# A recommendation tower on one core: block rows on two queues, another order of table pieces, and VectorE's late one-hots by a compare that also sums

### What is the reference?

```python
# ids: 2048 x 32; each of 32 tables has 1000, 1250, 12500 or 125000 rows of 64 floats
e = jnp.stack([tbl_f[ids[:, f]] for f in range(32)], axis=1)   # 2048 x 32 x 64
s = jnp.sum(e, axis=-1)                                        # 2048 x 32
z = s[:, ROW] * s[:, COL]                                      # all 496 pairs of fields
h = jnp.concatenate([z, dense_ctx], axis=1)                    # 512 columns
h = jnp.maximum(h @ W_top1 + b_top1, 0.0)                      # 512 x 512
h = jnp.maximum(h @ W_top2 + b_top2, 0.0)                      # 512 x 256
y = h @ W_top3                                                 # 256 x 1
```

### Which lines change?

The block rows of tiles 0 and 1 are issued three by SyncE and three by ScalarE, with a semaphore for each half, and before pack 2; those of tiles 2 and 3 follow ScalarE's one-hots one by one; the stores of the block numbers come after the block rows of tile 4. Packs 2 and 3 are issued after the stores of the row numbers, packs 4 and 5 after their first load back. W2, W3 and some loads of numbers change places. The lookups of tile 0 stand after distances 3, 8 and 13 instead of 7, 9 and 11. VectorE sums the first scanned piece of table t + 1 in iteration t, ahead of the pair products, and in iteration 0 builds tile 1's scanned one-hots before it sums pieces. TensorE in iteration 0 runs the second layer's first half before the scanned lookup. VectorE's one-hots of tiles 5 to 7 (L549, and L559 for t of 5 and more) are made with a second operation, an addition with `accum_out`, which writes the sum of each partition to a tile `matches` that nothing reads. The rest rewrites conditions that have the same value as before with these sizes.

```diff
@@ -97,6 +98,16 @@
 
 
 LOOK_AT = order_of_looks()
+
+
+def scan_onehots(t):
+
+    return SCAN_PIECES * sum(SCANNED_IN[u] > 0 for u in range(t + 1))
+
+
+def scan_arrivals(t):
+
+    return 16 * sum(SCANNED_IN[u] > 0 for u in range(t % 2, t + 1, 2))
 
 
 def gather_arrivals(t, g):
@@ -216,6 +227,7 @@
         scan_parts = sb("scan_parts", [P, SCANS, SCAN_PIECES, PARTS, SCAN_ROWS], bf16)
         scan_all = sb("scan_all", [P, 2, 2, SCAN_TB], fp16)
         scan_onehot = sb("scan_onehot", [P, 2, SCAN_PIECES, SCAN_TB], bf16)
+        matches = sb("matches", [P, TILES, SCAN_PIECES + 1], fp32)
         scan_picked = sb("scan_picked", [PARTS * SCAN_ROWS, 2, SCAN_TB], bf16)
 
         index = sb("index", [P, CHUNKS, NG], i32)
@@ -265,7 +277,7 @@
         bias_split = sem("bias_split")
         onehot_built = sem("onehot_built")
         parts_found = sem("parts_found")
-        block_rows_in = [sem(f"block_rows_in{pair}") for pair in range((MEASURED + 1) // 2)]
+        block_rows_in = [[sem(f"block_rows_in{pair}{half}") for half in range(2)] for pair in range((MEASURED + 1) // 2)]
         distance_in = sem("distance_in")
         distances_in_psum = sem("distances_in_psum")
         distances_found = sem("distances_found")
@@ -301,21 +313,17 @@
 
             return 64 * half + 32 * (pair % 2)
 
-        def load_block_rows(eng, pair):
-
-            for half in range(2):
-                first = half * P // 2 + pair * PAIR_PARTITIONS
-                own = slice(first, first + PAIR_PARTITIONS)
-                for part in range(DISTANCE_ROWS):
-                    row = rows_of_pair(pair, half) + part
-                    eng.dma_start(block_rows[row:row + 1, :, :].rearrange("o b n -> o (b n)"), block_parts[own, part, :]
-                                  ).then_inc(block_rows_in[pair], 16)
-
-        def store_numbers(eng, dram, numbers, stored):
-
-            for half in range(2):
-                eng.dma_start(dram[:, half * HALF:(half + 1) * HALF], numbers[half * P // 2:(half + 1) * P // 2, :]
-                              ).then_inc(stored, 16)
+        def load_block_row(eng, pair, half, part):
+
+            first = half * P // 2 + pair * PAIR_PARTITIONS
+            row = rows_of_pair(pair, half) + part
+            eng.dma_start(block_rows[row:row + 1, :, :].rearrange("o b n -> o (b n)"),
+                          block_parts[first:first + PAIR_PARTITIONS, part, :]).then_inc(block_rows_in[pair][half], 16)
+
+        def store_numbers(eng, dram, numbers, half, stored):
+
+            eng.dma_start(dram[:, half * HALF:(half + 1) * HALF], numbers[half * P // 2:(half + 1) * P // 2, :]
+                          ).then_inc(stored, 16)
 
         def own_banks(t, half):
 
@@ -360,16 +368,18 @@
             sp.dma_start(index[:, :, :], ids_rows).then_inc(index_in, 16)
             load_pack(0)
             load_pack(1)
+            sp.wait_ge(parts_found, 3)
+            for part in range(DISTANCE_ROWS):
+                load_block_row(sp, 0, 0, part)
+            sp.wait_ge(blocks_found, 1)
+            store_numbers(sp, row_dram, row_small, 0, rows_stored)
+            store_numbers(sp, row_dram, row_small, 1, rows_stored)
             load_pack(2)
-            sp.wait_ge(parts_found, 3)
-            load_block_rows(sp, 0)
             load_pack(3)
-            sp.wait_ge(blocks_found, 1)
-            store_numbers(sp, row_dram, row_small, rows_stored)
+            sp.wait_ge(rows_stored, 32)
+            load_rows(0)
             load_pack(4)
             load_pack(5)
-            sp.wait_ge(rows_stored, 32)
-            load_rows(0)
             sp.dma_start(ones_sb[:, :], ones.bitcast(bf16)).then_inc(const_in, 16)
             load_dense(0)
             load_rows(1)
@@ -377,16 +387,16 @@
             sp.wait_ge(tables_split, 1)
             load_scanned(0, 0)
             load_scanned(0, 1)
-            sp.dma_start(W2_sb[:, :, :], W2.rearrange("(k p) n -> p k n", p=P)).then_inc(second_weights_in, 16)
             sp.wait_ge(scan_stored, 16)
             load_scan_numbers(1)
+            sp.dma_start(W2_sb[:, :, :], W2.rearrange("(k p) n -> p k n", p=P)).then_inc(second_weights_in, 16)
             sp.wait_ge(tables_split, 2)
             load_scanned(0, 2)
-            sp.dma_start(W3_sb[:, :], W3.broadcast_to([P, H2])).then_inc(third_weights_in, 16)
-            load_dense(1)
             sp.wait_ge(row_picked, LOOK_AT[0, 2] + 1)
             load_rows(2)
             load_scan_numbers(2)
+            load_dense(1)
+            sp.dma_start(W3_sb[:, :], W3.broadcast_to([P, H2])).then_inc(third_weights_in, 16)
             sp.wait_ge(tables_split, LOOKS)
             for k in range(SCAN_PIECES):
                 load_scanned(1, k)
@@ -399,7 +409,7 @@
                         sp.wait_ge(scan_summed, SCAN_PIECES * t + k + 1)
                         load_scanned(t + 2, k)
                 if t + 3 < TILES:
-                    sp.wait_ge(scan_onehot_built, SCAN_PIECES * (t + 1))
+                    sp.wait_ge(scan_onehot_built, scan_onehots(t + 1))
                     sp.wait_ge(row_picked, LOOK_AT[t + 1, LOOKS + scan_looks(t + 1) - 1] + 1)
                     load_scan_numbers(t + 3)
                 if t + 2 < SCANS:
@@ -485,33 +495,40 @@
             act.dma_start(b1_sb[:, :], b1).then_inc(first_bias_in, 16)
             act.wait_ge(ids_in, 16)
             act.activation(distance[:, 1, 0, 0:1], one_of_p, ACT.Square).then_inc(distances_found, 1)
-            act.wait_ge(blocks_found, 2)
-            store_numbers(act, block_dram, block_small, blocks_stored)
-            load_block_rows(act, 1)
+            act.wait_ge(parts_found, 3)
+            for part in range(DISTANCE_ROWS):
+                load_block_row(act, 0, 1, part)
             for q in range(PACKS):
                 onehot_pack(0, q)
-            act.wait_ge(blocks_found, 4)
-            act.dma_start(scan_dram.rearrange("s t n -> s (t n)").rearrange("s (p x) -> p s x", p=P),
-                          scan_small[:, :, :]).then_inc(scan_stored, 16)
+                load_block_row(act, 1, q // DISTANCE_ROWS, q % DISTANCE_ROWS)
             for n in range(PACKS, PACKS_TO[0]):
                 onehot_pack(n // PACKS, n % PACKS)
+                if n == PACKS:
+                    act.wait_ge(blocks_found, 4)
+                    act.dma_start(scan_dram.rearrange("s t n -> s (t n)").rearrange("s (p x) -> p s x", p=P),
+                                  scan_small[:, :, :]).then_inc(scan_stored, 16)
             act.wait_ge(distances_in_psum, 2 * PACKS)
-            load_block_rows(act, 2)
+            for half in range(2):
+                for part in range(DISTANCE_ROWS):
+                    load_block_row(act, 2, half, part)
+            for half in range(2):
+                store_numbers(act, block_dram, block_small, half, blocks_stored)
             copy_sums(0)
             copy_right(0, 0)
             copy_right(0, 1)
             act.wait_ge(first_bias_in, 16)
             for t in range(TILES):
                 prepare = t + 1 < TILES
-                if t in LATE:
+                stream = t + 1 < len(PACKS_TO)
+                if stream:
                     ahead = [(n // PACKS, n % PACKS) for n in range(PACKS_TO[t], PACKS_TO[t + 1])]
                 else:
                     ahead = [(t + 2, q) for q in range(DVE_PACKS[t + 2], PACKS)] if t + 2 < TILES else []
-                first = 2 if t in LATE else 1
+                first = 2 if stream else 1
                 for u, q in ahead[0:first]:
                     onehot_pack(u, q)
                 first_units(t, 0)
-                for u, q in ahead[first:] if t in LATE else ahead[1:2]:
+                for u, q in ahead[first:] if stream else ahead[1:2]:
                     onehot_pack(u, q)
                 if prepare and t not in LATE:
                     copy_sums(t + 1)
@@ -521,7 +538,7 @@
                 if prepare:
                     copy_right(t + 1, 0)
                     copy_right(t + 1, 1)
-                if t not in LATE:
+                if not stream:
                     for u, q in ahead[2:]:
                         onehot_pack(u, q)
 
@@ -548,16 +565,22 @@
                 dve.wait_ge(looked_up, LOOK_AT[t - DEEP, (DVE_PACKS[t] - 1) // 2] + 1)
                 dve.tensor_scalar(packs_of(onehot[:, t % DEEP, :, :].rearrange("p s n -> p (s n)"), 0, DVE_PACKS[t]),
                                   packs_of(block_all[:, b, :], 0, DVE_PACKS[t]),
-                                  block_of_p[0], None, ALU.is_equal).then_inc(onehot_built, 1)
+                                  block_of_p[0], 0.0, ALU.is_equal, ALU.add, accum_out=matches[:, t, SCAN_PIECES:]
+                                  ).then_inc(onehot_built, 1)
 
             def build_scan_onehot(t):
                 b, n = t % 2, SCANNED_IN[t] * TB
-                dve.wait_ge(scan_in[b], 16 * ((t + 1) // 2))
-                if t >= 3:
+                dve.wait_ge(scan_in[b], scan_arrivals(t))
```

(61 more changed lines are left out.)

### Where does the old version spend its time?

One profiled execution on the slowest core, in us unless ns is written; L12 is line 12 of the kernel. 1 busy time (PEld: TensorE's weight loads), 2 busy tenths in 40 slices (PEclk: granted clock), 3 DMA queues, 4 the chain that ended last, 5 costly groups with the idle time before them and its releaser, 6 DMA issues.

```text
span 176.4 us, 2505 instructions
## 1 busy us (share of the span) xinstructions
PE 139.7 (79%) x912; PEld 101.3 (57%) x912; DVE 115.6 (66%) x229; ACT 77.7 (44%) x106; POOL 112.0 (64%) x112
## 2 busy tenths in 40 slices
PE   0000566388991998988899889999999999999994
PEld 0000111155561765666568648787877878788883
DVE  4997299945897249993999865459638827543101
ACT  2100699521581023912296263557739655114120
POOL 2777777777777777777777877778779774000000
PEclk9999999999998799999999999999999999999999
DMA  5999999999999997337212542415510111000000
GB/s 192 416 338 218 350 347 268 282 346 330 279 350 347 397 342 249 120 113 270 57 23 73 159 154 64 122 34 160 191 29 15 27 33 22 0 4 0 0 0 2
DMA packets 12731, 29.64 MB, mean 168 GB/s; under 512 B 3824, under 2 KB 8048, under 8 KB 10928
## 3 DMA queue, kind: packets, MB, share of 16 engines
q1 hardware_dynamic: 7776, 25.37, 43.3%
q0 software_dynamic: 3456, 3.55, 8.6%
q10 hardware_dynamic: 1488, 0.58, 1.6%
HBM read 29.13 MB, written 0.13 MB: 166 GB/s over the span
## 4 chain that ended last, share of the span: by engine, by line
PE 55%; DVE 18%; DMA 18%; SPq 4%; issue 3%; ACT 1%; DVEq 0%
PE ps_others L874 14%; PE ps_h1b L856 12%; PE ps_h1a L856 11%; DMA rows<-in_tbl 11%; DMA rows<-in_small_tables 6%; DVE scan_sums L622 6%; PE ps_look L808 3%; PE ps_pairs L844 3%; PE ps_others L825 3%; PE ps_look L773 3%; DVE picked L570 2%; SPq L311 2%; SPq L353 2%; DMA number_and_count<-in_ids_slots 2%; DVE sums L664 1%
## 5 line engine op out<-in xcount | busy, mean ns | idle before, releaser
L435 POOL DMA_INDIRECT gathered<-in_tbl,index x108 | 111.8, 1035 | 35.6 <-issue 32.0
L856 PE MATMUL ps_h1a<-z,W_sb 128*128 128x256 f32 x128 | 33.3, 403 | 2.0 <-DVE z L616 1.4
L856 PE MATMUL ps_h1b<-z,W_sb 128*128 128x256 f32 x128 | 31.1, 387 | 0.0
L874 PE MATMUL ps_others<-W_sb,h 128*128 128x256 f32 x120 | 29.6, 391 | 0.0
L856 PEld LDWEIGHTS ps_h1a<-z,W_sb 128*128 128x128 f32 x128 | 24.3, 198 | 8.0 <-issue 3.9
L453 ACT ACTIVATE onehot<-ps_pairs,number_and_count 128x1024 bf16<-128x1024 f32 x15 | 16.9, 1126 | 25.0 <-PE ps_pairs L794 25.0
L856 PEld LDWEIGHTS ps_h1b<-z,W_sb 128*128 128x128 f32 x128 | 23.2, 190 | 4.5 <-issue 1.9
L874 PEld LDWEIGHTS ps_others<-W_sb,h 128*128 128x128 f32 x120 | 22.6, 198 | 3.0
L794 PE MATMUL ps_pairs<-block_rows,distance_sb 3*128 3x256 bf16 x60 | 7.6, 341 | 20.0 <-DMA block_rows<-block_parts 18.4
L570 DVE SCALAR_TENSOR_TENSOR picked<-row_all,number_and_count,ps_look 128x512 bf16<-128x512 uint8 x24 | 17.7, 742 | 8.6 <-PE ps_look L773 8.1
L622 DVE TENSOR_REDUCE scan_sums<-rows 128x33 f32<-128x2112 f32 x9 | 20.9, 2346 | 2.5 <-DMA rows<-in_tbl 2.5
(11 more groups left out here) (75 smaller groups left out, 148.7 us busy)
## 6 DMA issues: line engine op xcount, KB each, us to landing
rows<-in_tbl SPq DMA_DIRECT2D x9, 1056.0 KB, 17.3
rows<-in_small_tables SPq DMA_DIRECT2D x5, 1152.0 KB, 10.2
block_all<-block_dram SPq DMA_DIRECT2D x3, 768.0 KB, 5.2
scan_all<-scan_dram SPq DMA_DIRECT2D x5, 384.0 KB, 3.9
gathered<-in_tbl,index POOLq DMA_INDIRECT x108
row_all<-row_dram SPq DMA_DIRECT2D x8, 192.0 KB
W_sb<-in_W SPq DMA_DIRECT2D x1, 1024.0 KB, 16.4
rows<-in_small_tables SPq DMA_DIRECT2D x1, 832.0 KB, 14.1
```

The lines of the kernel that those rows point to most:

```text
L435: pool.indirect_dma_start(gathered[:, b, n, :], None, tables[GATHERED[f]], bass.IndirectOffsetOnAxis(index[:, t * TILE_CHUNKS + c, f:f + 1 ...
L856: last = pe.matmul(ps_h1[n // 2][:, n % 2 * TB:(n % 2 + 1) * TB], W1_sb[:, k, n * P:(n + 1) * P], z[:, b, k, :], start=(k == 0), stop=(k = ...
L874: last = pe.matmul(out_units, h1[:, k, c * P:(c + 1) * P], W2_sb[:, k, :], start=False, stop=(k == KT - 1))
```

### What were the times without the change?

| | |
|---|---|
| time, median of 3 runs | 179.8 us (179.5 to 180.37) |
| the profiled execution | 178.18 us, its span 176.4 us |
| PE (TensorE matmul) busy | 139.7 us, 79% |
| DVE (VectorE) busy | 115.6 us, 66% |
| POOL (GpSimd) busy | 112.0 us, 64% |
| ACT (ScalarE) busy | 77.7 us, 44% |
| DMA | 29.64 MB, mean 168 GB/s |
| chain that ended last | PE 55%, DVE 18%, DMA 18%, SP's queue 4% |

### What was expected?

The prediction took inputs to bound the kernel up to about 100 us, then TensorE without a gap. 179.8 - 7 + 6.3 = 179.1 us, stated as 178.6 because VectorE may absorb some; range 175.0 to 181.8.

### Did it help?

The edit cost 3.3% of the run time.

The changed kernel takes 185.06 us (184.2 to 187.03, 4 runs), the kernel before 179.65 us (177.31 to 180.37, 4 runs). The ratio, taken from the runs within 1.5% of the fastest of their kernel alone, is 1.0328, 95% interval 1.0274 to 1.0381. The changed kernel is slower by about 5.4 us, where 178.6 us was forecast with a range of 175.0 to 181.8.

The account below looks back on a forecast made before the run.

Parts of the forecast that it names:

- This term: Summing compare in late tiles: builds of 3.4 and 2.9 us delay pick and TensorE's second scanned lookup; 6.3 us in all.
- tile 5's one-hots: Iteration 2: the slower summing compare on these one-hots was to cost 1 us.
- the first part: Up to about 100 us, bound by inputs: earlier loads 5.5 to 6 us, a moved scanned sum 1 more; 7 us off.
- The lookups of tile 0: Start of kernel: first distances at about 12 us instead of 18.39, so these lookups end some 6 us earlier.
- The third scanned piece of tile 0: Summed behind tile 1's last gather, landing about 2 us after issue at 45.25; parts at about 53 us instead of 56.3.
- The second layer's half: Tile 0: 2.87 us and a bias product, formerly between lookup and transposed sums, now fill TensorE's wait.
- summing one scanned piece earlier: Moving one scanned sum of 2.35 us per tile into VectorE's idle time was to give 1 us.
- the hope that VectorE absorbs some of the compare: VectorE may absorb some of the 6.3 us cost, so the sum of 179.1 was stated as 178.6 us.
- The case named as the other side: Gathers hold tile 1 longer, the front gives only 4 us, the compare costs its full 6.5: 182.3 us; slower had chance 0.3.

Follow-up runs that it names:

- the nearest kernel of its own session: Changed kernel with the plain compare and pack 2 issued ahead of the wait and stores of the row numbers: 180.04 us, ratio 1.0029.

### Why was the prediction wrong?

**The main cause: the compare that also sums.** VectorE makes half of the one-hots of the small tables, and all those of the scanned ones, for tiles 5 to 7. With `accum_out` the compare of 3072 elements takes 3.41 us instead of 1.81, the three of 768 elements 2.9 us instead of 1.07. TensorE's lookups and gathered sums of the next tile wait behind them: tiles 4, 5 and 6 take 2.8, 2.6 and 0.5 us longer, 5.9 us in sum. With the plain compare put back and all else kept changed the kernel took 179.55 us instead of 185.06; with the summing compare as the only edit the old kernel went from 178.99 to 185.65 us. With each plain compare done twice and no sum the kernel took 183.58 us, so it is VectorE's time before the pick, not the accumulator, that TensorE waits for.

**This term was forecast right: 6.3 us, against 5.9 between the traces and 5.5 and 6.7 by the two pairs of times above.** The pace of about 1 ns per element, read off picks of 512 and 256 elements, gave 3.4 and 2.9 us, and that is what ran. The path was right too: build, then pick, then the second scanned lookup, in a part where TensorE has no gap. Inside the sum two pieces were off and cancelled. One more us was forecast for tile 5's one-hots, which are made beside the layers of tile 2. It didn't come, because behind the products VectorE waits for another lookup there anyway: from the first layer of tile 2 to that of tile 4 it is 34.7 us with either compare. And the lookups that need the one-hots themselves wait 0.47 us each in three tiles, which was overlooked. The Trainium skill, "VectorE: DVE Perf Modes", section "The perf-mode tier table", lists `tensor_scalar` from and to SBUF with modes of twice and four times the base pace. The trace agrees for the plain compare (3072 elements in 1.81 us); the table has no row for a compare that sums, and its 3.41 us for 3072 elements and 1.00 us for 768 are 1.05 ns per further element, about the pace of the picks.

**The step that failed: the first part was to gain 7 us, and gained nothing.** With the plain compare all the new orders together came out at 179.55 us against 178.99. The forecast had tile 1 ready about 6 us earlier and 1 us from moving a sum. But the first-layer matmuls that wait for tile 1's last products start at 69.26 us instead of 67.06, 2.2 us later. Three readings were wrong.

*The lookups of tile 0 were to end 6 us earlier; the last one starts 0.7 us later (32.57 against 31.90 us).* The block rows did come 4.8 us earlier, at 13.61 us, but they were only one of two inputs. The other is the sums of packs 2 and 3. Pack 2 is issued at 10.45 us instead of right at the start, pack 3 right behind it, as late as before (11.19), and is summed at the same 21.7 us. TensorE's next distances stand behind the lookup that needs it, and ScalarE's one-hots stand still for 3.2 us with them. From 10 to 11 us the DMA engines move 75 GB/s, beside 400 in the slice from 4.6 to 9.2 us: the large transfers had run dry. Bringing pack 2 forward by 1.4 us gained 1.3 us at one lookup and lost 1.1 at the next, since the stores went behind it.

*The third scanned piece of tile 0 was to give its parts at 53 us; it gave them at 57.7, later than the 56.3 before.* The forecast had the gathers of tile 1 land 2 us after their last issue, and this piece summed right behind them. The last of the 34 gathers is issued by 46.3 us and VectorE's wait ends at 52.89 us, 6.6 us later, in a stretch where the DMA engines are busy all the time (share 1.02 at 337 GB/s). The size of 2 us had been shown by no row. But VectorE's own work held the piece more: its first two pieces, 4.61 us of sums, begin only at 46.44 us, and its wait for the gathers is 0.99 us of what followed. From these rows gathers in time would have given the parts at 56.7 us, an estimate. The wait varies: VectorE came out of it between 52.86 and 54.68 us in the other kernels that kept this order of VectorE's work, and at 53.00 with the old order and the new compare, where the trace of the kernel before shows none. With the piece summed before the gathered rows the kernel took 177.62 us, 1.9 us less than with the plain compare alone (or some 2.4 us less than the nearest kernel of its own session): this order was a real brake.

*The second layer's half was to fill the wait at no cost.* In the old kernel TensorE waited 3.55 us for those parts, and then had that half of the layer (2.87 us) as its first long piece of work. It moved ahead of the wait, but the wait behind it was still 4.87 us, and from the lookup at 57.75 us to 67.0 us TensorE meets matmuls and short waits at a granted clock of 0.50, the 1.2 GHz level: the eight matmuls of the layer's other half take 3.62 us instead of 1.89. In the old order the clock was full again 3.2 us after the lookup, and with the summing compare as the only edit 3.9 us after it, though that wait was 8.17 us. So the stretch from the lookup to those first-layer matmuls takes 11.51 us instead of 10.46, although the half layer has left it; the forecast had it shorter by 2.87. With that half of the layer computed three times, so that TensorE waits only 0.52 us, the stretch took 7.87 us at full clock. That kernel took 177.54 us, 2.0 us less, and 175.6 and 176.4 us in the two of its four runs that kept the full clock. That the place of the half layer is what keeps the clock low is read from these traces; no run moved it alone. The Trainium skill, "TensorE: Matmul & The Clock Gate", section "HAM oscillation — how this bites in real kernels", describes a wait for DMA that puts TensorE back to its slow level for the work that follows. The trace agrees on what follows, 3.62 us for eight matmuls instead of 1.89; here the wait is for VectorE's parts.

**What was forecast right in the first part:** summing one scanned piece earlier was to bring 1 us. The stretch from the products of tile 1 to those of tile 3 takes 36.5 us after and 37.8 before, 1.3 us less. This is why of the 2.2 us lost at tile 1 only 1.1 are left at tile 4.

**The range** (175.0 to 181.8) missed because even its upper end needs 4.3 us of early gain beside the 6.3 of the compare. The sum itself was 179.1 us, and was then lowered to 178.6 on the hope that VectorE absorbs some of the compare, which no row supported: TensorE had no gap from 107 us on. The case named as the other side, 182.3 us, still granted 4 us of early gain; with none it would have been 186.

### What carries over to other kernels?

Giving a fast elementwise operation a second result can double its time: price it at the pace per element of a slow operation of the same trace, then look whether a busy engine waits behind it. An earlier start is worth only what its last gate lets through, so list every input that the next stage waits for and find a row for the landing of each, above all for small transfers that share full DMA engines with large ones; and add up the work that the engine's own order puts in front. Where TensorE's work is moved ahead of a wait that stays, see from the granted clock what the work behind the wait then costs.

### What did the runs show of the hardware?

A gather of GpSimd lasts as long as VectorE's plain compares beside it, and is not lengthened beside the summing one. The timelines of POOL before, with the compare done twice, and after, at the same tile:

```profile
118.40 3.20 POOL L435 DMA_INDIRECT gathered<-in_tbl,index  x1 [0.31 <-issue]
```

```profile
119.94 6.00 POOL L445 DMA_INDIRECT gathered<-in_tbl,index  x1 [0.30 <-issue]
```

```profile
122.69 0.95 POOL L445 DMA_INDIRECT gathered<-in_tbl,index  x1 [0.31 <-issue]
```

A gather that takes 0.95 us otherwise took 3.20 us beside 2.9 us of plain compares and 6.00 us beside twice as many. All that fell beside the 6.1 us of summing compares took 0.94 or 0.95 us. The Trainium skill, "SBUF — State Buffer", section "Who interferes with whom", says that VectorE in a mode that uses both ports and GpSimd shut each other out for the whole instruction, and that the form of `tensor_scalar` that also writes out its accumulator has no such mode. The three rows agree, but for one thing: by that section whoever comes first has the ports, and the gather at 118.40 us began 0.3 us ahead of the compares and was still the one held. It is worth nothing here: GpSimd's busy time falls from 111.8 to 103.4 us, but it then waits for VectorE to free its buffers (5.3 us from 92 us on, 0.6 us before), as the gathers were not what tiles 4 to 7 waited for.

Two waits of TensorE of 2.55 and 2.02 us with 0.5 us of matmuls between them lowered the granted clock as much as one of 4.87 us did: 0.50 from 58 to 66 us in both kernels. How long it stays low went with what came behind the wait: 3.2 and 3.9 us after the lookup where eight long matmuls followed it directly (waits of 3.55 and 8.17 us), 9.2 us where transposes and short waits came first (a wait of 4.87 us). Executions of one kernel differ in this: of 13 of the kernel before in one session the two fastest, 177.08 and 177.46 us, were the two with a mean granted clock of 1.00; the median was 178.99.
